# A two-layer retention, attention and mixture kernel: order of work joined anew at four seams, two scatter sums in place of three, 16 places for row numbers, three key buffers

### Which function is being tuned?

```python
# layer 0, retention; the scores are summed over all sequences before the maximum
Q, K, V = einsum(xh, Wh), einsum(kh, Wh), einsum(vh, Wh)
A = maximum(abs((Q K^T / sqrt(hd) * decay).sum(over batch)), 1.0)
O = A @ V
Y = (O - mean(O)) / sqrt(var(O) + GN_EPS) * gamma + beta
x = x + (relu(xn @ wg) * Y) @ wo
# layer 0, mixture: scores = softmax(h @ gate_w.T), the 6 largest, weights cw
y = sum_e cw[:, e] * ((silu(h @ w_gate[e].T) * (h @ w_up[e].T)) @ w_down[e].T)
# layer 1, attention, causal within each sequence of 64, 16 heads of width 16
attn = softmax(where(causal, q k^T / 4, -10000)); x = x + attn @ v
# layer 1, mixture: the 4 largest within the 2 best of 4 groups, weights scaled to sum 1,
# plus a shared SwiGLU of width 352 on all tokens
```

### Which lines change?

- `META` is 16 in place of 8: the row numbers and weights of 16 tiles are held, and SP waits for the scatter 16 tiles back and no longer for the one 8 back.
- `SUMS` is 2 in place of 3: scatter i adds into sum i % 2, waits for scatter i - 2, and attention adds one loaded sum to x and no longer two. `RING` has 10 places on five semaphores.
- Keys have three buffers for the first four turns, then two as before. The keys of turn 2 are loaded behind the first sums, the values follow one turn earlier, the shared slabs are loaded at turn 5 and no longer before turn 3.
- In retention DVE takes the group statistics of a tile ahead of the product of the tile before it.
- The gate and up products of slab 0 run in turns 17 and 18 of retention (their weights split on POOL at turn 12), and the row numbers of block 1 are made before the weights are spread.
- In the slab loop DVE splits the next slab's weights ahead of this slab's product with the routing weights; the logits of blocks 2 and 3 move one step.
- The sum of the slabs, its statistics, the layer norm of the first attention tiles, and the first query's transposes move from ahead of the expert tiles of layer 0 into them.
- In attention the statistics of the tile before come ahead of taking in the sums, and two slabs are split three turns later.

The diff, cut to its core (`...` marks what is left out; the semaphore declarations are left out too):

```diff
@@ -66,9 +66,9 @@
 FIRST = 0, TILES[0]
-XG, YS, META = 4, 4, 8
-SUMS = 3
-RING = 5
+XG, YS, META = 4, 4, 16
+SUMS = 2
+RING = 10
 C_BASE, C_STEP, C_ROW, C_TILE, C_TOKEN = 0, E, 2 * E, 2 * E + NT, 2 * E + NT + 1
@@ -229,7 +229,7 @@
             first = PAIRS * VW + TPB * 2 * E if ln == 3 and j < 2 else 0
-            return bank[1 if ln == 3 and j < 2 else 5][:, first:first + TPB * E].rearrange("p (t e) -> p t e", t=TPB)
+            return bank[3 if (ln, j) == (1, 1) else 1 if ln == 3 and j < 2 else 5][:, first:first + TPB * E].rearrange("p (t e) -> p t e", t=TPB)
@@ -259,7 +259,7 @@
             if ln == 2:
-                return bank[0][:, 0:D]
+                return bank[TILES[0] % 2 if t == 0 else 0][:, 0:D]
@@ -333,9 +333,17 @@
+        def key_slot(t):
+
+            return t % 3 if t < TPB else 1 + t % 2
+
+        def keys_loaded(t):
+
+            return 16 * (1 + sum(key_slot(n) == key_slot(t) for n in range(t)))
+
         def keys_at(t):
...
-            at = late if t == 0 else key_width * ((t - 1) % 2)
+            at = (late, 0, key_width)[key_slot(t)]
             return arena[:, at:at + key_width]
@@ -420,6 +428,10 @@
+            def load_keys(t):
+                at_least(sp, s_done, max([n + 1 for n in range(t) if key_slot(n) == key_slot(t)], default=0))
+                sp.dma_start(keys_at(t), keys_d[t]).then_inc(keys_in[key_slot(t)], 16)
+
             send_pads(0)
@@ -429,11 +441,7 @@
                 if i == XG:
-                    sp.dma_start(keys_at(0), keys_d[0]).then_inc(first_keys_in, 16)
-
-            def load_keys(t):
-                at_least(sp, s_done, t - 1)
-                sp.dma_start(keys_at(t), keys_d[t]).then_inc(keys_in[t % 2], 16)
+                    load_keys(0)
@@ -441,24 +449,25 @@
                 u, row = (t - TPB) % RING, slice(P * (t - TPB), P * (t - TPB + 1))
-                at_least(sp, summed, t - TPB - RING + 1)
-                sp.dma_start(x[:, t, :], sums_d[0][row, :]).then_inc(sums_in[u], 16)
+                at_least(sp, summed, t - TPB - RING // 2 + 1)
+                sp.dma_start(x[:, t, :], sums_d[0][row, :]).then_inc(sums_in[u % (RING // 2)], 16)
                 for n in range(1, SUMS):
-                    sp.dma_start(sums[:, u, n - 1, :], sums_d[n][row, :]).then_inc(sums_in[u], 16)
+                    sp.dma_start(sums[:, u, n - 1, :], sums_d[n][row, :]).then_inc(sums_in[u % (RING // 2)], 16)
...
             load_values(0)
-            load_keys(2)
             all_scattered(FIRST[1])
...
                 load_sums(t)
-            for m in range(SHARED_SLABS):
-                sp.dma_start(w_raw[:, m, :], w1_d[m]).then_inc(slab_in, 16)
+            load_keys(2)
             for t in range(3, NT):
                 load_keys(t)
-                if 3 < t < 3 + NBLK:
-                    load_values(t - 3)
+                if 2 < t < 2 + NBLK:
+                    load_values(t - 2)
+                if t == 5:
+                    for m in range(SHARED_SLABS):
+                        sp.dma_start(w_raw[:, m, :], w1_d[m]).then_inc(slab_in, 16)
                 if t + 5 < NT:
@@ -520,10 +529,18 @@
+            def first_up(m):
+                up = slice(0, 2 * DK * P)
+                pool.wait_ge(up_hi, m + 1)
+                pool.tensor_tensor(w_lo[:, m, up], w_raw[:, m, up], w_hi[:, m, up], ALU.subtract) \
+                    .then_inc(first_up_split, 1)
+
             for t in range(NT):
...
                     norm_scale(1, (t - PREP_FROM) // TPB)
+                if t == 12:
+                    first_up(0)
                 pool.wait_ge(g_relu, t + 1)
@@ -534,12 +551,6 @@
-            def first_up(m):
-                up = slice(0, 2 * DK * P)
-                pool.wait_ge(up_hi, m + 1)
-                pool.tensor_tensor(w_lo[:, m, up], w_raw[:, m, up], w_hi[:, m, up], ALU.subtract) \
-                    .then_inc(first_up_split, 1)
-
             def first_down(m):
@@ -555,16 +566,16 @@
-            first_up(0)
             norm_scale(1, NBLK - 1)
...
                 send_rows(1, j, 0, TPB)
-            norm_scale(2, 0)
             pool.wait_ge(sums_set, 16 * (2 * SUMS - 1 + NBLK - 1))
             for i in range(FIRST[0], FIRST[1]):
+                if i == FIRST[0] + 6:
+                    norm_scale(2, 0)
                 pool.wait_ge(ey_evac, i + 1)
@@ -594,8 +605,8 @@
                     add_attention(t - 2)
-                if t in (5, 6):
-                    split_slab(t - 5)
+                if t in (8, 9):
+                    split_slab(t - 8)
                 if t >= NT - 2:
@@ -735,6 +746,10 @@
                         act.activation(sge[:, i % 2], bank[2 + i % 2][:, 0:HID], ACT.Silu).then_inc(esilu_ready, 1)
+                    if layer == 0 and i in (first + 10, first + 11):
+                        normalise(2, i - first - 10)
+                    if layer == 0 and i == last:
+                        queries(0)
                     if i >= first + 2:
@@ -743,9 +758,6 @@
-            for t in range(2):
-                normalise(2, t)
-            queries(0)
             expert_tiles(0)
@@ -774,8 +786,8 @@
                         high(3, TPB * j + 2 * (m - 1) + 1)
-                if i in (4, 5):
-                    slab_high(i - 4)
+                if i in (6, 7):
+                    slab_high(i - 6)
             act.wait_ge(att_norm, NT)
@@ -980,6 +992,12 @@
             for i in range(NT + 3):
+                if i < NT:
+                    p = i % 2
+                    dve.wait_ge(o_done, i + 1)
+                    chain(dve.bn_stats(gn_stats[:, p, :], bank[p][:, 0:D]))
+                    at_least(dve, gn_ready, i - 1)
+                    dve.bn_aggr(gn_mv[:, p, :], gn_stats[:, p, :]).then_inc(gn_var, 1)
                 if 1 <= i <= NT:
@@ -988,12 +1006,6 @@
                     dve.tensor_tensor(wy[:, p], wy[:, p], gate_b[:, p], ALU.add).then_inc(wy_ready, 1)
-                if i < NT:
-                    p = i % 2
-                    dve.wait_ge(o_done, i + 1)
-                    chain(dve.bn_stats(gn_stats[:, p, :], bank[p][:, 0:D]))
-                    at_least(dve, gn_ready, i - 1)
-                    dve.bn_aggr(gn_mv[:, p, :], gn_stats[:, p, :]).then_inc(gn_var, 1)
                 if i >= 3:
@@ -1063,21 +1075,20 @@
+            router_norm(1, 1)
+            row_places(1, 1)
             dve.wait_ge(weights_ready, 1)
...
                 q = m % 2
+                if 2 <= m + 1 < STEPS:
+                    split_up(m + 1)
                 dve.wait_ge(silu_ready, m + 1)
                 dve.tensor_tensor(sgc[:, q], sg[:, q], weights[:, 0, m // HALF_SLABS], ALU.mult).then_inc(sgc_ready, 1)
-                if 2 <= m + 1 < STEPS:
-                    split_up(m + 1)
                 dve.wait_ge(up_done, m + 1)
...
                     split_down(m)
-                if m == 0:
-                    router_norm(1, 1)
-                    row_places(1, 1)
                 if m in (2, 6):
@@ -1096,11 +1107,6 @@
                 dve.tensor_tensor(h_lo[:, q], h[:, q], h_hi[:, q].bitcast(F32), ALU.subtract).then_inc(h_lo_ready, 1)
-            add_sum(0)
-            dve.wait_ge(y_added, 1)
-            for t in range(TPB):
-                tile_stats(2, t)
-
             def expert_tiles(layer):
@@ -1108,6 +1114,11 @@
                         dve.tensor_copy(xTe[:, (i + 1) % 2], bank[(i + 1) % 2][:, 0:D]).then_inc(xt_evac, 1)
+                    if layer == 0 and i == first - 1:
+                        add_sum(0)
+                        dve.wait_ge(y_added, 1)
+                    if layer == 0 and first < i <= first + TPB:
+                        tile_stats(2, i - first - 1)
                     if i >= first + 1:
@@ -1123,9 +1134,9 @@
                 u = (t - TPB) % RING
-                dve.wait_ge(sums_in[u], 16 * SUMS * ((t - TPB) // RING + 1))
-                chain(dve.tensor_tensor(x[:, t, :], x[:, t, :], sums[:, u, 0], ALU.add))
-                chain(dve.tensor_tensor(x[:, t, :], x[:, t, :], sums[:, u, 1], ALU.add))
+                dve.wait_ge(sums_in[u % (RING // 2)], 16 * SUMS * ((t - TPB) // (RING // 2) + 1))
+                for n in range(1, SUMS):
+                    chain(dve.tensor_tensor(x[:, t, :], x[:, t, :], sums[:, u, n - 1], ALU.add))
                 tile_stats(2, t, summed)
@@ -1159,11 +1170,11 @@
                                       ALU.mult).then_inc(att_norm, 1)
-                for t in TAKEN.get(i, ()):
-                    take_sums(t)
                 if i >= 3:
...
                     tile_stats(3, i - 3)
+                for t in TAKEN.get(i, ()):
+                    take_sums(t)
                 for j, m in stages:
@@ -1361,6 +1372,20 @@
                 last.then_inc(g_done, 1)
+
+            def half(m, out, base):
+                for k in range(DK):
+                    w = slice(base + P * k, base + P * (k + 1))
+                    last = three(out, (w_hi[:, m % 2, w], w_lo[:, m % 2, w]), (x_hi[:, 0, k], x_lo[:, 0, k]),
```

(60 more changed lines are left out.)

### Where does the old version spend its time?

The page is one execution under the profiler, slowest core; times in us unless marked ns, Lnnn a source line. Parts: engine busy times, 40 slices in busy tenths (PEclk is TensorE's granted clock), DMA queues, the critical chain, the costliest instruction groups (busy, mean ns, idle before and its releaser), DMA issues.

```text
span 945.4 us, 17370 instructions
## 1 busy us (share of the span) xinstructions
PE 796.7 (84%) x4397; PEld 582.4 (62%) x4417; DVE 496.2 (52%) x1377; ACT 315.2 (33%) x681; POOL 470.7 (50%) x495
## 2 busy tenths in 40 slices
PE   5876798997899999999967777688879999999940
PEld 3555677786577767676723354467667777777730
DVE  5366665876344434443446967537533444444438
ACT  4135464443223323233333535234212333333310
POOL 2166467774355555555543633667742343434320
PEclk9999899999799999999997889859998999999985
DMA  9400057995466666666589543239633333333338
GB/s 314 161 1 23 23 197 264 311 340 186 112 102 103 106 96 96 102 104 101 84 251 392 203 136 108 93 117 405 246 119 82 101 104 105 98 104 104 93 132 318
DMA packets 106829, 145.05 MB, mean 153 GB/s; under 512 B 35562, under 2 KB 87150, under 8 KB 104176
## 3 DMA queue, kind: packets, MB, share of 16 engines
q1 hardware_dynamic: 83888, 104.07, 34.5%
q0 software_dynamic: 22848, 39.87, 18.5%
HBM read 95.35 MB, written 54.03 MB: 158 GB/s over the span
## 4 chain that ended last, share of the span: by engine, by line
PE 45%; DMA 13%; DVE 13%; POOL 10%; issue 8%; SPq 7%; ACT 3%; POOLq 0%; DVEq 0%; ACTq 0%
PE psum L1492 14%; PE psum L1511 10%; DMA sums<-w_raw,meta 6%; POOL region L554 6%; DMA meta<-region 4%; PE psum L1483 3%; PE psum L1501 3%; PE psum L1548 2%; SPq L414 1%; POOL sums L572 1%; PE psum L1577 1%; SPq L413 1%; PE psum L1243 1%; SPq L415 1%; DVE work L1148 1%
## 5 line engine op out<-in xcount | busy, mean ns | idle before, releaser
L1492 PE MATMUL psum<-arena,w_raw 128*128 x664 | 230.8, 471 | 5.9 <-issue 4.9
L572 POOL DMA_INDIRECT sums<-w_raw,meta x87 | 135.1, 1552 | 105.1 <-DMA meta<-region 72.2
L1511 PE MATMUL psum<-arena,w_raw 88*128 x664 | 170.6, 379 | 0.0
L1115 DVE COPY w_raw<-psum 88x256 f32<-88x256 f32 x166 | 69.8, 420 | 173.8 <-PE psum L1501 173.8
L554 POOL DMA_INDIRECT region<-arena,place_idx x136 | 138.4, 1018 | 40.9 <-issue 40.9
L610 POOL DMA_INDIRECT parts<-w_raw,meta x79 | 77.7, 983 | 134.8 <-ACT w_raw L743 117.8
L1492 PEld LDWEIGHTS psum<-arena,w_raw 128*128 128x128 f32 x664 | 115.0, 193 | 47.1 <-issue 12.3
L743 ACT ACTIVATE w_raw<-psum,meta 128x256 f32<-128x256 f32 x166 | 78.7, 474 | 126.6 <-PE psum L1511 125.8
L1511 PEld LDWEIGHTS psum<-arena,w_raw 88*128 88x128 f32 x664 | 112.8, 190 | 9.2
L737 ACT ACTIVATE work<-psum 128x176 f32<-128x176 f32 x166 | 52.7, 318 | 185.3 <-PE psum L1492 185.3
L1110 DVE COPY w_raw<-psum 128x256 f32<-128x256 f32 x166 | 70.4, 424 | 78.8 <-PE psum L1483 78.8
(11 more groups left out here) (254 smaller groups left out, 1275.0 us busy)
## 6 DMA issues: line engine op xcount, KB each, us to landing
w_raw<-region SPq DMA_DIRECT2D x166, 128.0 KB
arena<-in_wexp SPq DMA_DIRECT2D x32, 608.0 KB
arena<-in_keys SPq DMA_DIRECT2D x16, 1024.0 KB, 5.0
w_raw<-in_w SPq DMA_DIRECT2D x25, 384.0 KB, 5.2
arena<-parts SPq DMA_DIRECT2D x16, 512.0 KB, 9.8
region<-xn SPq DMA_DIRECT2D x34, 144.0 KB, 1.8
arena<-in_vals SPq DMA_DIRECT2D x4, 1088.0 KB, 8.4
sums<-in_pad SPq DMA_DIRECT2D x2, 1536.0 KB, 10.8
```

The lines of the kernel that those rows point to most:

```text
L572: pool.indirect_dma_start(sums_d[i % SUMS], bass.IndirectOffsetOnAxis(ap=meta[:, i % META, 0:1].bitcast(U32), axis=0), ys[:, i % YS, :], N ...
L1115: dve.tensor_copy(hTe[0:HALF_HID, j % 2], bank[4 + j % 2][0:HALF_HID, 0:D]).then_inc(eht_evac, 1)
L1492: last = pe.matmul(bank[2 + i % 2][:, 0:2 * HID], xTe[:, i % 2, P * k:P * (k + 1)], experts[:, bass.ds(at[i] + 2 * HID * k, 2 * HID)], sta ...
L1511: last = pe.matmul(bank[6 + j % 2][:, 0:D], hTe[0:HALF_HID, j % 2, P * k:P * (k + 1)], experts[0:HALF_HID, bass.ds(at[j] + (2 * DK * HID + ...
```

### What were the times without the change?

| what | value |
|---|---|
| time before, median of 3 runs | 948.79 us (947.63 to 950.79) |
| the profiled execution's own time, and its span | 947.24 us, 945.4 us |
| PE, DVE, POOL, ACT busy, share of the span | 84%, 52%, 50%, 33% |
| window 0 to 94 us (loads, retention): PE busy, DVE, POOL, granted clock | 67.65, 51.47, 41.24 us, 0.98 |
| window 94 to 176 (end of retention, slabs) | 69.18, 53.60, 52.76 us, 0.92 |
| window 176 to 236 (slabs) | 55.41, 43.84, 38.64 us, 1.00 |
| window 236 to 262 (first expert tiles) | 21.67, 7.97, 9.28 us, 0.80 |
| window 262 to 474 (expert tiles of layer 0) | 205.23, 86.79, 124.06 us, 1.00 |
| window 474 to 510 (seam to attention) | 21.17, 17.88, 11.92 us, 0.81 |
| window 510 to 640 (attention) | 99.86, 87.30, 69.50 us, 0.82 |
| window 712 to 906 (expert tiles of layer 1) | 194.00, 84.10, 73.80 us, 0.99 |

### Did it help?

New time over old: 0.9747, so faster.

The changed kernel takes 925.41 us (median of 4 runs, 923.21 to 928.62); the kernel before, run beside it, takes 949.79 us (947.63 to 953.97). The ratio is 0.9747, with a 95% interval of 0.971 to 0.9784: faster by 2.2 to 2.9%. The profiled execution took 926.52 us, its span is 924.7 us, against 945.4 us before.

The account below looks back on a forecast made before the run. The prediction held that no engine is full throughout and each stage has its own limit, so it summed by stage: 6 - 3 + 2 + 8 + 6 + 3 = 22 us gained, so 927 us, between 914 and 940.

Parts of the forecast that it names:

- the early turns of retention: Retention, early turns: with statistics first, the next tile's no longer wait for POOL and ACT; about 6 us gained over eight turns.
- the tiles: Expert tiles: with 16 places a row load no longer waits for a scatter eight tiles back; 8 of 11 us gained.
- the seam behind retention: Seam to the slabs: row numbers' matmuls stand before the spreading of the weights and wait for DVE's last routing; 3 us lost.
- attention: Attention: 6 us gained from loads, issues, slabs and a third buffer, and 3 us from one add fewer.
- two sums would not pace the tiles: Expert tiles: each scatter waits for the second before it, landing in 4.12 us, 2.06 a tile, under 2.49.
- DVE's own work: Retention, early turns: what is left of the 4.01 us turn, estimated at 3.2 to 3.4 us a turn.
- the slack: Seam to the slabs: a slack stretch into which slab 0's gate and up products, about 2.8 us of PE, move.
- The first layer norm off the path: Start of the expert tiles: the first layer norm leaves the path; 2 us gained.
- 0.85 us an add: Attention: one add fewer, 0.85 us in the row, 12 times, half on the path; 3 us gained.
- the one on the loads: Attention: a MB less beside the last scatter, four fewer issues, slabs later and a third key buffer; 6 us gained.
- The strongest other way: Expert tiles: scatters landing in 5.5 us pace tiles at 2.75 us, costing 23 us; 955 us; slower given 0.03.

### Why was the prediction right in its total, and where its terms were off?

The forecast was 927 us, between 914 and 940, summed from stretches; 925.41 us came. The total was right with several terms off in both directions, and that they made each other good is luck: the early turns of retention, the tiles and the slabs gave more than forecast, the seam behind retention and attention less.

The main cause of the gain is in layer 0's expert tiles: from the first tile's transposes to the first attention scores the changed kernel takes 223.8 us where it took 235.2. With only the number of places for row numbers put back from 16 to 8, the stretch takes 239.9 us and the kernel 939.7 us instead of 925.4. With 8 places SP cannot load rows for a tile before the scatter 8 tiles back has landed: from 255 to 450 us it waits 35 times for that in the kernel before (21.9 us), 27 times with the 8 places put back, and never with 16; and PE, which in this window waits for no row load with 16 places, does so with 8. The prediction argued this and priced it at 8 us; the stretch gives 11.5.

That two sums would not pace the tiles was right, by half of its argument. With a landing of 4.12 us two sums allow a scatter every 2.06 us, less than the 2.49 us of a tile, and PE's tiles take the same with two sums (223.8 us) as with three (224.1). But POOL does wait for earlier scatters, 22.4 us in all with two sums and 1.5 us with three: 15 of the 87 scatters had to wait, and 14 of them went 4.55 to 6.22 us after the second before them. With 16 places that lag never reaches PE. With two sums and only 8 places the tiles take 4.7 us more than in the kernel before, with three sums and 8; the prediction weighed the two changes one by one. Whether the missing third sum causes those 4.7 us is not shown, as the two kernels differ in other work too.

The early turns of retention were forecast to save about 6 us in eight turns; they save 8.65 (32.46 to 23.81 us). The step that failed is that DVE's own work, put at 3.2 to 3.4 us a turn, would be what is left. A turn takes 2.90 us, and the chain of waits runs through PE (start us, us, what):

```profile
55.29 0.66 PE psum L1400 x4
55.95 0.22 PE psum L1368 x2
56.16 0.86 PE psum L1373 x4
57.03 0.29 PE psum L1410 x2
57.33 0.86 PE psum L1417 x4
58.19 0.66 PE psum L1400 x4
```

From 54 to 61 us PE is busy 6.99 of 7 us and DVE 6.19: at full clock PE's matmuls fill the turn. From 60 to 68 us no engine fills it, DVE with 6.78 of 8 us (2.46 a turn), POOL 6.92 and PE 7.04. The estimate of DVE's work had taken the product at 1.03 us, as it stood in the chain of before, in every turn; in the turns at 56.89 and 59.79 us of the changed kernel it takes 0.67 us. By the Trainium skill, SBUF — State Buffer, Who interferes with whom, a DVE instruction with two SBUF inputs contends with a GpSimd instruction that reads SBUF, and the order of issue decides who blocks. The trace of before agrees as to POOL's long reads: the product took 1.02 us at 74.30 us, where a POOL product of 256 columns started at the same time. It took 0.45 us at 69.79 us, beside a POOL instruction on 4 columns. With only the old order of statistics put back, the changed kernel takes 934.06 us. So the order pays 7 to 9 us, although retention in the pair of profiles shows only 2.6: turns 8 to 13 took 31.56 us in the changed kernel's profile and 24.77 in the one of before, at a granted clock of 0.74 against 0.92. That is not the new order's doing: with the old order put back these turns took 30.75 us at a clock of 0.68, and a kernel with the same retention as the changed one had 28.29 us there. Whether the rest of the change has a part in it is open, as the only profile with 24.77 us is the one of before.

The seam behind retention was forecast to cost 3 us and costs 6.5 (11.8 to 18.3 us from the last group statistics to the spreading of the weights). The chain of waits of the changed kernel shows both halves of it (start us, us, what):

```profile
116.50 0.53 PE psum L1254
117.03 0.43 PE psum L1255
...
120.30 0.23 PE psum L1254
...
125.08 0.21 DVE mask L925
125.28 0.05 issue
125.33 0.31 PE psum L1312 x5
125.64 0.05 issue
125.69 0.39 PE psum L1303
```

The gate products of slab 0 take 2.7 us (116.50 to 119.16) and its up products 1.4 us (120.30 to 121.70), on the chain and not in the slack that the prediction put them in, and the spreading (L1303) stands behind the row numbers' matmuls (L1312), which wait for the mask that DVE makes at 125.08, 3.4 us after the last projection began (121.70); PE stands 2.76 us for it. Together that is 6.8 us of the chain. The prediction named no row for the slack; where the turn's own chain runs through PE, an added product lengthens it in full. The prediction missed what pays most of this back: the logits of blocks 2 and 3 stood in PE's order ahead of a gate product and waited for DVE. With only the logits put back one step earlier, the slab stage takes 106.1 us where the changed kernel takes 101.4, so the move saves 4.7 us.

The first layer norm off the path ahead of the expert tiles: 2 us forecast, 1.8 measured in the pair (12.6 to 10.8 us); the seven changed kernels have 10.2 to 12.2 us there, and the move was not tried by itself.

In attention the forecast was 9 us and 5.5 came, and its reasons were half wrong. One of its terms does not follow from its own row: 0.85 us an add, 12 times, half of them on the path, is 5.1 us and not 3. With three sums put back attention takes 157.3 us, with two 151.6, so one sum fewer gives 5.7 us there by this pair of profiles, with fewer loads and one add less a tile; over the whole kernel it is 3.1 us.

The step that failed is the one on the loads: that a MB less beside the last scatter, and slabs later, would gain. The new order of SP's issues, which was forecast to help, costs. With the keys of turn 2 issued ahead of the wait for the last scatter, as before, and the shared slabs in their old place, attention takes 145.6 us and the kernel 917.88 us instead of 925.4. The prediction read the last scatter's landing of 9.98 us as the cost and cleared the way for it. But the landing is 6.4 us with that MB of keys beside it and 4.2 us without: the MB is worth 2.2 us of it, and what made up the rest of the 9.98 was not told apart. In exchange turn 2's scores run 20.4 us after turn 0's and no longer 11.4, as SP does not issue their keys before the last scatter has landed; turn 4's still run 5.8 us later. The third key buffer is worth nothing that these runs show: in the kernel of 917.88 us attention takes 145.6 us with it, and 143.8 us with two buffers (920.54 us in all). What then gives another 5.8 us from 157.1 to 145.6 (11.5 less the sums' 5.7) was not tried apart: statistics ahead of the sums on DVE and the slab splits three turns later are left. All these stretches are of one profile each, and four profiles of kernels with one and the same attention differ by up to 4.4 us.

The strongest other way, scatters that pace the tiles at 2.75 us and 955 us in all, did not come: from first to last the 87 scatters take 216.2 us, 2.51 us a tile, and 72 of them wait for no earlier one.

### What carries over to other kernels?

Price a change of buffers together with what makes the buffers come free: 16 places for row numbers take the scatters off PE's path, and with them the 22.4 us that POOL waits for the two sums cost PE nothing; with 8 places and two sums the tiles were slower than before. Before a transfer is held back to let another land sooner, ask which of the two the next engine waits for; here 2.2 us gained on a scatter put turn 2's scores back by 9 us, and with the slabs moved too the kernel took 7.5 us more. And products moved into a stage whose turn runs through the same engine cost their full time there, 4.1 us here, however idle the engine looks over a window.

### What did the runs show of the hardware?

The granted clock in the middle of retention differs from profile to profile of programs that are the same up to there (but for one more sum set to zero at the start in one of them): turns 8 to 13 took 26.66, 28.29, 31.50, 31.56, 31.64 and 31.67 us in six of them, with turns 0 to 8 between 23.69 and 23.81 us in all. In the slow case four matmuls of the gate take 1.71 us, in the profile of before mostly 0.87. The clock goes to the lower of its levels, 1.2 GHz, in parts of these turns (0.53 from 89 to 92 us, 1.00 from 92 to 95), in which PE has just waited 1.50 us for DVE once a turn, and it is back at 1.00 behind them, from 101 us. The Trainium skill, TensorE: Matmul & The Clock Gate, in "A second HAM failure mode: psum-queue depth-cycling", tells of a kernel whose PE idles for moments between groups of matmuls and whose clock goes up and down for it; the traces agree in kind. Which execution falls into it is open, and about 5 us of any one profile hang on it (26.66 to 31.67), so a stretch through it is to be compared in more than one.
